# Splitting the experts' weights in the projection stage instead of in the attention loop

## What was changed

The load, the cast, the subtraction and the store of a piece leave the attention loop and go to the first stage, one piece for each of its 64 tiles. The buffers become four deep. SyncE, at the head of tile T, first stores the parts of piece T-4 and then loads piece T, ahead of the tile's h store; ScalarE casts piece t-1 in step t, after its q/k cast; GpSimd subtracts piece T-4 after the rstd of tile T.

```diff
+        piece = m.sb("piece", [P, 4, C])
+        wparts = m.sb("wparts", [P, 4, 2, C], F16)
...
+            def piece_of(b, t):
+                sp.dma_start(piece[:, t % 4], a["w12"][ds(b, 1), t].rearrange("e p n -> (e p) n")).then_inc(piece_in[t % 4].sem, 16)
+            def piece_parts(b, t):
+                sp.wait_ge(piece_lo.sem, piece_lo.done(b * NT + t))
+                sp.dma_start(dr["weight_pieces"][ds(b, 1), t], wparts[:, t % 4]).then_inc(piece_out[t % 4].sem, 16)
+            def body(b, first, last):
                 for t in range(NT):
                     T = b * NT + t
+                    if t >= 4:
+                        piece_parts(b, t - 4)
+                    elif not first:
+                        piece_parts(b - 1, t + 4)
+                    piece_of(b, t)
                     sp.wait_ge(h_done.sem, h_done.done(T))
...
+            def weight_low(t, T):
+                pool.wait_ge(piece_hi.sem, piece_hi.done(T))
+                nc.gpsimd.tensor_tensor(wparts[:, t, 1], piece[:, t], wparts[:, t, 0], ALU.subtract).then_inc(piece_lo.sem, 1)
...
                     nc.gpsimd.tensor_tensor(rstd[:, t:t + 1], veps[:, t:t + 1], mhalf[:], ALU.pow).then_inc(rstd_done.sem, 1)
+                    if not first:
+                        weight_low(t, T - 4)
...
+            def weight_high(b, t, T):
+                act.wait_ge(piece_in[t % 4].sem, piece_in[t % 4].done(b * (NT // 4) + t // 4))
+                act.wait_ge(piece_out[t % 4].sem, piece_out[t % 4].freed(b * (NT // 4) + t // 4, 1))
+                nc.scalar.copy(wparts[:, t % 4, 0], piece[:, t % 4]).then_inc(piece_hi.sem, 1)
...
                     if t or not first:
                         qk_t(*at(b, t - 1))
+                        weight_high(*at(b, t - 1) if t else (b - 1, NT - 1, b * NT - 1))
...
 (attention, SyncE)
-                    if g == 1:
-                        piece_of(b, nb)
...
-                    if g == 7:
-                        sp.wait_ge(piece_lo.sem, piece_lo.done(blk))
-                        sp.sem_inc(pass_s, 1)
-                        sp.dma_start(dr["weight_pieces"][ds(b, 1), ds(nb, 1)], parts[:]).then_inc(piece_out.sem, 16)
...
 (attention, GpSimd)
-                    if g == 6:
-                        weight_low(blk)
...
 (attention, ScalarE)
-                    if g == 6:
-                        weight_high(blk)
```

More of the change, by code:

```diff
@@ L141, in embed_and_project @@
         gr_store = m.count("gr_store", 16, credit=1)
+        piece_in = [m.count(f"piece_in{k}", 16) for k in range(4)]
+        piece_hi = m.count("piece_hi")
+        piece_lo = m.count("piece_lo")
+        piece_out = [m.count(f"piece_out{k}", 16, credit=1) for k in range(4)]
         block = ctx.enter_context(nc.Block())
@@ L169, in _ @@
             sp.dma_start(ident[:], a["ident"]).then_inc(weights.sem, 16)
-            for stores in (*v_store, *qt_store, *h_store, top_store, gr_store):
+            for stores in (*v_store, *qt_store, *h_store, top_store, gr_store, *piece_out):
                 stores.start(sp)
-            with sp.Fori(0, B) as b:
+            def piece_of(b, t):
[4 more added lines that the diff above has]
+            def body(b, first, last):
                 for t in range(NT):
                     T = b * NT + t
+                    if t >= 4:
[3 more added lines that the diff above has]
+                    piece_of(b, t)
                     sp.wait_ge(h_done.sem, h_done.done(T))
@@ L194, in _ @@
                 sp.dma_start(dr["gram"][ds(b, 1)], gram[:]).then_inc(gr_store.sem, 16)
+            images(sp, body)
+            for t in range(4, NT):
+                piece_parts(B - 1, t)
+            for stores in piece_out:
+                sp.wait_ge(stores.sem, stores.done(TILES // 4 - 1))
             for stores in v_store:
@@ L209, in _, with four @@
             pool.wait_ge(half_ready.sem, 2)
-            with pool.Fori(0, TILES // 4) as quad:
+            def weight_low(t, T):
+                pool.wait_ge(piece_hi.sem, piece_hi.done(T))
+                nc.gpsimd.tensor_tensor(wparts[:, t, 1], piece[:, t], wparts[:, t, 0], ALU.subtract).then_inc(piece_lo.sem, 1)
+            def four(quad, first):
                 for t in range(4):
@@ L217, in _ @@
                     nc.gpsimd.tensor_tensor(rstd[:, t:t + 1], veps[:, t:t + 1], mhalf[:], ALU.pow).then_inc(rstd_done.sem, 1)
+                    if not first:
+                        weight_low(t, T - 4)
+            four(0, True)
+            with pool.Fori(1, TILES // 4) as quad:
+                four(quad, False)
+            for t in range(4):
+                weight_low(t, TILES - 4 + t)
         @block.scalar
@@ L259, in _ @@
             qk_t(*at(B, -1))
+            weight_high(*at(B - 1, NT - 1))
         @block.vector
@@ L700, in attention @@
         dest = [m.sb(f"dest{n}", [P, 1], U32) for n in range(2)]
-        piece = m.sb("piece", [P, C])
-        parts = m.sb("parts", [P, 2, C], F16)
         ps_s = m.ps("ps_s", [P, 2, 512])
@@ L764, in attention @@
         out_set = m.count("out_set", 16, credit=1)
-        piece_in = m.count("piece_in", 16)
         late_in = m.count("late_in", 16 * 5)
-        piece_hi = m.count("piece_hi")
-        piece_lo = m.count("piece_lo")
-        piece_out = m.count("piece_out", 16, credit=1)
         pm_set = m.count("pm_set")
@@ L797, in keys_of @@
                     sp.dma_start(keys[j * HD:(j + 1) * HD], dr["keys"][ds(b, 1), part]).then_inc(k_in.sem, 16)
-            def piece_of(b, r):
-                sp.dma_start(piece[:], a["w12"][ds(b, 1), ds(r, 1)].rearrange("e r p n -> (e r p) n")).then_inc(piece_in.sem, 16)
             def h_of(blk):
@@ L864, in image @@
                 work(b, NT - 1, b * NT + NT - 1, follow, last=last)
-            for stores in (piece_out, out_set):
-                stores.start(sp)
+            out_set.start(sp)
             queries(0, 0, 0)
@@ L882, in _ @@
             sp.wait_ge(late_in.sem, late_in.done(0))
-            sp.wait_ge(piece_out.sem, piece_out.done(NB - 1))
         @block.gpsimd
@@ L948, in scattered @@
                                                  ).then_inc(sent.sem, 16)
-            def weight_low(blk):
-                pool.wait_ge(piece_hi.sem, piece_hi.done(blk))
-                nc.gpsimd.tensor_tensor(parts[:, 1], piece[:], parts[:, 0], ALU.subtract).then_inc(piece_lo.sem, 1)
             def body(blk, first, last):
@@ L1020, in new_high @@
                                ).then_inc(new_hi.sem, 1)
[L1022 to L1025, removed]
             def weights(s, g, second, saved):
```

## The program it belongs to

```python
h = patches @ W.T + b + pos                      # 8 x 1024 x 256
z = layernorm(h)
q, k, v = split(z @ w_qkv.T + b_qkv)             # 8 heads of 32
a = mix(dots*scale, dots**2*riem_scale, (qgr@kgr.T)**2*grassman_scale)   # qgr, kgr: QR factors of q, k
h = h + softmax(a) @ v @ w_proj.T + b_proj
xn = layernorm(h)
w_full = softmax(top2(xn @ Wr + br))             # scattered to 8 experts
for e in range(8):
    g = gelu(xn @ W1[e] + b1[e])
    y += (g @ W2[e] + b2[e]) * w_full[..., e]
out = h + y
```

## Baseline

| what | before |
|---|---|
| time, median of 3 | 4321.52 us |
| the profiled execution: its own time; span | 4323.71 us; 4321.8 us |
| busy share: TensorE, VectorE, ScalarE, GpSimd | 86%, 66%, 64%, 44% |
| same four, 40 to 240 us (first stage), in 200 us | 168.1, 130.2, 42.7, 30.4 us |
| same four, 600 to 3600 us (attention), in 3000 us | 2750.5, 2063.1, 2214.4, 1382.1 us |
| granted TensorE clock, the same two stretches | 0.89, 0.98 of full |
| ScalarE cast of a piece; GpSimd subtraction (64 each) | 0.407; 0.670 us |
| issue to landing of a piece's store; of an h store | 2.2; 1.7 us |
| issue of a piece's load, one at 1514.50 us | 0.37 us |

### Profiler output for the unedited kernel

The page is one execution under the profiler, slowest core; times in us unless marked ns, Lnnn a source line. Parts: engine busy times, 40 slices in busy tenths (PEclk is TensorE's granted clock), DMA queues, the critical chain, the costliest instruction groups (busy, mean ns, idle before and its releaser), DMA issues. The chain is left out here.

```text
span 4321.8 us, 129961 instructions
## 1 busy us (share of the span) xinstructions
PE 3721.5 (86%) x45413; PEld 1870.9 (43%) x45413; DVE 2867.2 (66%) x6885; ACT 2765.4 (64%) x4675; POOL 1880.9 (44%) x1519
## 2 busy tenths in 40 slices
PE   7880289989998998999899989998998999859997
PEld 4550144434443444444444444443444444436664
DVE  5667367766766676677666766775767677636664
ACT  1220177767776776777677767776777677636663
POOL 1115244444444444444444444444444444425555
PEclk9995599999998999999999999999999999979998
DMA  3431488888887888788888878888888788657884
GB/s 100 123 110 36 90 179 193 194 193 189 195 191 185 190 190 198 181 193 195 186 191 189 190 182 194 193 194 188 194 189 194 187 192 194 159 148 192 195 191 101
DMA packets 430147, 753.43 MB, mean 174 GB/s; under 512 B 216071, under 2 KB 336824, under 8 KB 362568
## 3 DMA queue, kind: packets, MB, share of 16 engines
q1 hardware_dynamic: 395400, 713.07, 70.1%
q0 software_dynamic: 28608, 33.86, 4.3%
q10 hardware_dynamic: 6016, 5.08, 0.4%
HBM read 123.85 MB, written 94.18 MB: 50 GB/s over the span
## 5 line engine op out<-in xcount | busy, mean ns | idle before, releaser
L909 POOL TENSOR_TENSOR p_f_l<-p_by_query,p_f_h 128x1024 f16<-128x1024 f32 x512 | 1094.2, 2137 | 1211.7 <-DVE p_f_h L1137 1210.4
L1141 DVE TENSOR_REDUCE p_mx<-p_ps_a 128x1 f32<-128x512 f32 x1024 | 701.9, 685 | 237.1 <-PE p_ps_a L1395 233.2
L1374 PE MATMUL p_ps_s<-p_keys,p_q_s 96*32 96x512 f16 x8192 | 645.0, 392 | 166.9 <-ACT p_by_head L993 70.2
L993 ACT COPY p_by_head<-p_ps_s 128x1024 f32<-128x1024 f32 x512 | 518.4, 1013 | 374.5 <-DMA p_by_query<-p_by_head 199.4
L1037 ACT ACTIVATE p_p<-p_ps_a,p_st 128x512 f32<-128x512 f32 x1024 | 699.0, 689 | 45.5 <-DVE p_st L1146 30.0
L1189 DVE COPY p_pt<-p_ps_t 128x1024 f32<-128x1024 f32 x512 | 621.5, 1214 | 71.0 <-PE p_ps_t L1408 71.0
L997 ACT ACTIVATE p_by_head<-p_ps_s 128x1024 f32<-128x1024 f32 x512 | 524.9, 1025 | 182.6 <-PE p_ps_s L1374 177.5
L1408 PE MATMUL p_ps_t<-p_ident,p_p 128*128 128x128 f32 x4096 | 569.6, 283 | 25.1 <-DVE p_q_s L1234 21.3
L1395 PE MATMUL p_ps_a<-p_dd,p_mixer 64*64 64x512 f32 x4096 | 563.9, 621 | 0.0
L1408 PEld LDWEIGHTS p_ps_t<-p_ident,p_p 128*128 128x128 f32 x4096 | 447.1, 143 | 257.7 <-issue 175.6
L1004 ACT ACTIVATE p_dd<-p_by_query 128x1024 f32<-128x1024 f32 x512 | 541.0, 1057 | 1.3 <-DMA p_by_query<-p_by_head 1.3
(11 more groups left out here) (214 smaller groups left out, 5296.5 us busy)
## 6 DMA issues: line engine op xcount, KB each, us to landing
p_by_query<-p_by_head SPq DMA_DIRECT2D x4096, 128.0 KB, 2.4
p_wt<-weights_d SPq DMA_DIRECT2D x78, 512.0 KB, 4.1
p_rows<-sorted_d SPq DMA_DIRECT2D x39, 520.0 KB, 6.2
p_q_s<-parts_d SPq DMA_DIRECT2D x384, 32.0 KB, 1.8
p_keys<-parts_d SPq DMA_DIRECT2D x24, 512.0 KB, 7.5
h_d<-p_hc SPq DMA_DIRECT2D x64, 128.0 KB, 1.7
v_d<-p_vs SPq DMA_DIRECT2D x64, 128.0 KB, 1.9
parts_d<-p_qt_hi SPq DMA_DIRECT2D x64, 128.0 KB, 2.4
```

The costliest lines, as they stand in the source:

```text
L909: nc.gpsimd.tensor_tensor(f_l[:, k], by_query[:, t, 0], f_h[:, k], ALU.subtract).then_inc(fl_done.sem, 1)
L993: nc.scalar.copy(by_head[:, pb, hq, 0], ps_s[:]).then_inc(d_out.sem, 1)
L1141: nc.vector.tensor_reduce(mx[:, g % 2, x:x + 1], ps_a[:, g % 2, x], AX_X, ALU.max).then_inc(mx_done.sem, 1)
L1374: last_mm = pe.matmul(ps_s[i * HD:(i + 1) * HD, mh], q_s[:, g // 4, kind, g % 2 * 4 + i, g // 2 % 2 * HD:(g // 2 % 2 + 1) * HD], keys[:, g ...
```

## Measured

New time over old: 1.0117, so slower.

The changed kernel takes 4373.84 us, the median of 4 runs (4355.13 to 4382.43), against 4322.6 us for the kernel before on the same chips (median of 4). The ratio is 1.0117, with a 95% interval of 1.0078 to 1.0155: slower by about 51 us.

A forecast was written before the change was run, and what follows sets the result against it. First stage bounded by SyncE's queue and the loop between VectorE, ScalarE and TensorE; in attention TensorE is 92% busy. 4321.5 + 73 (first stage) - 20 (attention) gives about 4374 us; forecast 4372, in 4332 to 4400.

The forecast's parts named there:

- The first stage lengthens by 73 us: First stage: the added store and load on SyncE's queue cost 10 us at one burst and 63 us at the other.
- The new stall at the burst that was free before: First stage, an image's other burst: piece's load lands late, ScalarE's next z cast moves from 129.13 to about 135; 6 us, 7 times.
- The later h store: First stage, burst that already stalls: two more issues ahead send h out about 1.2 us later, 8 times, 10 us.
- TensorE slow after each new stall: First stage: 3 us of slow TensorE after each of the 7 new stalls, within the 63 us.
- at about twice their duration: First stage, kernel before: TensorE's matmuls after the stall, where the next q/k projection is 3.13 us late.
- Attention gains 20 us: Attention loop without cast, subtraction and two issues per block: at most 64 x 0.43 = 27 us saved, 20 taken.
- is mostly free: Attention: SyncE queue time costs little, as the store's issue is followed by waits for TensorE, which is 92% busy.
- TensorE's wait for p_pt: Attention: 0.43 us behind small VectorE work that ran beside the subtraction; what is left to save, at most 27 us.

## Looking back

### Why the prediction was right, and where it was not

The forecast was 4372 us and 4373.84 us were measured. That the total is within 2 us is partly luck: misses in the terms below nearly cancel, and the time of one kernel spreads by more than 20 us.

**The first stage lengthens by 73 us: right, and it is the main cause.** It took 300.9 us before and 373.7 us after, +72.8 us, and the whole kernel lost 51 us because attention gave 23 back. The main cause is the position of the new load and store in SyncE's one queue, behind each burst of eight stores of the transposed q and k. With the same work behind the v store the stage took 366.7 us, and with it two tiles earlier besides, 322.2 us and the kernel 4328.14 us: 51 of the 73 us were order alone.

**The new stall at the burst that was free before: right in mechanism and size.** An image has two bursts; behind the first VectorE stalled already, and the second cost nothing. The forecast was that the piece would land about 6 us too late for ScalarE's next z cast, seven times, 42 us. It was worked out on the rows of the burst that already stalled, and its times held at the other. The trace has seven waits of VectorE for that cast of 6.1 to 6.4 us, 44.3 us in all, and an eighth of 4.1 us behind the first burst of the last image, which the forecast had not; ScalarE stood up to 9.2 us at the piece. Moving the load and the store behind h and v made such a wait up to 8.1 us long; moving them two tiles earlier, ahead of the burst, left 3.9 us of these waits in sum. One more thing waits there that I had not named: the cast also needs its output buffer free, and the store that frees it goes out just ahead of the load (at one burst 78.35 and 79.19 us). So an earlier load alone would probably not have helped much; it was not run, as the run with the work two tiles earlier moved both.

**The later h store: right in mechanism, 10 us forecast, 7.4 us measured.** The wait for it grew from 46.2 to 53.6 us. With the piece work put behind v it was 43.2 us.

**TensorE slow after each new stall: 21 us forecast, 16.4 us measured.** The step that was mis-sized is "3 us of slow TensorE each time". VectorE's wait for the projection grew from 51.9 to 68.3 us. Behind each of the seven new stalls it was 2.14 us long, where 0.40 us is usual. At the one looked at, 128x512 matmuls took 0.61 instead of 0.38 us at a granted clock of 0.52; that such matmuls run "at about twice their duration" holds in the kernel before for the distance from one to the next (0.43 us against 0.22), while their duration was 0.63 against 0.38 us. The errors nearly cancel: +6 us on the new wait, -3 us on h, -5 us on the clock, and 72.2 us in these waits against 73.

**What the forecast left out.** A tile with a piece takes SyncE about 2.5 us instead of 1.1 us, so by an estimate from the rows (4 x 2.5 us and a burst of 6.3 us) four tiles and a burst take it 16.3 us where the other engines need 14.9 us for four tiles without a stall (4 x 3.72 us). As long as the new stall is there SyncE can catch up meanwhile. Without that stall (the work two tiles earlier) a burst began 4.5 us late, the wait for h grew from 46.2 us in the kernel before to 62.1 us, and 21 us of the loss stayed. No run tells whether a better order avoids part of them.

**Attention gains 20 us: the number was near (23.4 us), the reason failed.** That it was near is luck. The step that failed was that queue time there "is mostly free" and that TensorE's wait for p_pt (a tile that VectorE copies behind a small addition), 0.43 us a block, is what is saved. With the cast and the subtraction alone put back, that wait was back with 24.0 us, and attention took 3208.4 us against 3211.3 us without them, a difference within the 4 us by which such profiles spread. TensorE waited that much less for the next scores buffer, which ScalarE frees and which hangs on the turning copies of SyncE's queue. With the two transfers alone put back, attention took 3222.3 us: 11 of the 23 us are queue and transfers. Nearly all of them lie at the seven image changes, where SyncE also issues keys and v: 1.4 us at each, and there ScalarE waited 82.1 us for turning copies instead of 69.2 us. With all of it back attention took 3233.1 us. The last 11 us come only with both together, about 7 of them at the image changes. That the store waits for the subtraction is not the reason: it goes out 12.4 to 15.6 us after it in 63 of 64 blocks. What is the reason stays open. It seems that the wait for p_pt no longer hides fully behind the turning copies when these come later, for TensorE waits 69.6 us for that buffer with all of it back, 24.0 us for p_pt besides, and 82.1 us for the buffer with the transfers alone (in the kernel before 70.2 and 23.6 us, after the change 76.0 and at most 1.3 us); this was only argued.

The slow addition itself was read correctly: p_taken, 128 x 8 elements on VectorE, took 533 ns (median) beside the GpSimd subtraction and 166 ns without. The Trainium skill, GPSIMD Engine Reference, section Specifications, has GpSimd share its SBUF interfaces with VectorE, with contention for VectorE instructions that have two SBUF inputs. This addition has two, and the trace agrees: 533 and 166 ns. At the one looked at, it ended with the subtraction (both at 1602.2 us).

The Trainium skill, DMA: Bandwidth & Descriptors, section "Anatomy of one DMA — SWDGE (gpsimd) path", is about transfers that GpSimd issues; it adds of the DMA engines in general that they do not wait on semaphores, and that any such wait happens on the sequencer that issues, before the transfer is handed over. SyncE's queue in the first stage agrees: the piece's load waits for nothing of its own, and at the new stall it still goes out only at 79.19 us, behind all that SyncE had to wait for and issue, although it takes only 2.3 us (median) from issue to landing.

### What to carry to other kernels

Work that is moved into a stage with idle engines can still cost time, if its transfers join the one queue that bursts there: find the burst, and see which engine needs the next thing behind it. Put both the load and the store that frees its buffer ahead of the burst, far enough that an in-order engine never meets them late, and then count the queue's own issue time per tile. And a wait that a change removes is a gain only if no other wait stands behind it: put it back alone and look at the span, not at the wait.

### What the runs showed that I had not expected

The part behind attention, the same in all kernels here, took 557.3 us in two profiles, 567.8 us in one and 575 to 578 us in the other five. What makes the difference stays open. The times of one kernel spread by as much or more: the kernel before has 4301.87 to 4333.41 us in 13 runs on one chip. For a question of 20 us the lengths of the stages in the traces served, and their spread was 4 us: attention took 3211.3, 3215.5 and 3212.1 us in three kernels that have it alike.

SyncE's issue time depends on what it issues: in the first stage a q/k store of the burst takes about 0.8 us from one to the next (four in 3.25 us), an h or v store 0.33 us, a piece's load 0.47 us (median) and a piece's store 0.57 us (median), although each moves 128 KB. The same issue can also take longer: with the work two tiles earlier, the load just ahead of the late burst took 1.59 us.
